# Attention of a graph network: the gate products moved to the turn of the iteration, the small maxima steps in fewer VectorE instructions

## The diff under test

The second products of the gates move from visits 8 and 10 to visits 13 and 15, gate_turn from 0 to 4, gate_first from 3 to 8; silu moves from ScalarE's visit 6 to 11 and tanh into the next iteration, at visits 2 and 3, with the store of the gates behind it. The load of the gather's indices is issued as soon as the gathers of that half have landed. The running maxima `run` and `top` lie side by side, so that one instruction makes both ends; the carry is kept in `around` itself; the keep factor is formed by three products in PSUM from ready tables (`taken`, `joint`) and copied once. The first visit's addition becomes a product of all heads with keep and then the same addition as for other visits.

```diff
             link.run(dve.tensor_tensor(same[:, :, :], dst_f[:, :, :], prev_f[:, :, :], ALU.is_equal))
             link.run(dve.tensor_copy(same0[:, :], same[:, :, 0]))
+            dve.tensor_scalar(taken[:, :, :], same0[:, :].unsqueeze(2).broadcast_to([P, NC, H]), -1.0, None, ALU.mult)
+            dve.tensor_scalar(joint[:, :], same0[:, :], -1.0, BIG, ALU.add, ALU.mult)
             link.run(dve.tensor_scalar(same[:, :, :], same[:, :, :], -1.0, BIG, ALU.add, ALU.mult))
             dve.tensor_reduce(alike[:, :], same[:, :, 1:P], AX.X, ALU.min)
...
+        maxima = sb("maxima", [R, 2 * P])
+        run, top = maxima[:, 0:P], maxima[:, P:2 * P]
         ends = sb("ends", [R, 2, U])
-        last = sb("last", [H, 1])
-        carry = sb("carry", [H, U + 1])
         back = sb("back", [H, U + 1])
-        around = sb("around", [H, 2, U])
-        through = sb("through", [H, 2, U])
+        around = sb("around", [H, 2, 2, U + 1])
+        through = sb("through", [H, U])
         spread = sb("spread", [R, 2, U])
         start = sb("start", [R, 2])
...
-        other = sb("other", [P, H])
-        same = sb("same", [P, H])
+        shrink = sb("shrink", [1, H])
         keep = sb("keep", [P, 2, H])
         psP = ps("psP", [P, BANKS, 512])
         psA = ps("psA", [P, 512])
         psE = ps("psE", [P, 512])
...
+         diff_up, weights_up, shrink_up, keep_in, keep_up, weighed, summed, added, linked) = (sem(n) for n in (
              "tiles_up", "hotT_up", "hot_up", "el_turned", "er_up", "ends_up", "ends_in", "around_up", "start_in",
...
@@ -1098,16 +1099,19 @@
 
         @block.sync
         def _(sp):
+            def sources(i, p):
+                sp.dma_start(index[:, p, :], M.src_col[:, bass.ds(i * U, U)]).then_inc(index_up[p], 16)
+
             def tables(i, p):
                 v = i * U
-                sp.dma_start(index[:, p, :], M.src_col[:, bass.ds(v, U)]).then_inc(index_up[p], 16)
                 row = M.local_row[bass.ds(v * P, U * P)].rearrange("(o n) -> o n", o=1)
                 sp.dma_start(local_b[:, p, :], row.broadcast_to([P, U * P])).then_inc(tables_up[p], 16)
                 sp.dma_start(local_c[:, p, :], M.local_col[:, bass.ds(v, U)]).then_inc(tables_up[p], 16)
                 sp.dma_start(apart[:, p, 0:P], M.apart[bass.ds(v * H, R), :]).then_inc(tables_up[p], 16)
-                for out, table, w in ((whole, M.whole, U), (alike, M.alike, U), (goes_on, M.goes_on, U + 1)):
+                for out, table, w in ((whole, M.whole, U), (alike, M.alike, U), (joint, M.joint, U + 1)):
                     line = table[bass.ds(v, w)].rearrange("(o n) -> o n", o=1)
                     sp.dma_start(out[:, p, :], line.broadcast_to([H, w])).then_inc(tables_up[p], 16)
+                sp.dma_start(taken[:, p, :], M.taken[bass.ds(v, 1), :]).then_inc(tables_up[p], 16)
 
             def attributes(i, p):
                 sp.load(blocks, block_r[:, bass.ds(i * U + EARLY[layer - 1] * QUAD, QUAD)])
@@ -1117,8 +1121,10 @@
 
             sp.dma_start(tile_r, M.tile.rearrange("(o n) -> o n", o=1)).then_inc(tiles_up, 16)
             sp.dma_start(block_r, M.block.rearrange("(o n) -> o n", o=1)).then_inc(tiles_up, 16)
-            tables(0, 0)
-            tables(1, 1)
+            for p in range(2):
+                sources(p, p)
+            for p in range(2):
+                tables(p, p)
             V1_d, b1_d, V2_d, b2_d = gates
             blocks = [sp.alloc_register(f"sp{layer}_block{v}") for v in range(QUAD)]
...
@@ -1153,7 +1159,8 @@
                 i = j * 2 + p
 
                 sp.wait_ge(gathered[p], j * (16 * U) + 16 * U)
-                sp.wait_ge(shrunk_up, i + 1)
+                sources(i + 2, p)
+                sp.wait_ge(keep_in, i + 1)
                 sp.wait_ge(hot_up, 4 * i + 4)
                 tables(i + 2, p)
...
@@ -1227,14 +1234,17 @@
                 pe.matmul(ends_p, K.head_of[:, :], ends[:, :, :], start=True, stop=True).then_inc(ends_in, 1)
                 yield
                 hold(pe, around_up, i + 1, passed_pe)
-                pe.matmul(start_p, K.rows_of[:, :], around[:, :, :], start=True, stop=True).then_inc(start_in, 1)
+                pe.matmul(start_p, K.rows_of[:, :], around[:, p, :, 0:U], start=True, stop=True).then_inc(start_in, 1)
                 yield
                 hold(pe, top_up, i + 1, passed_pe)
                 pe.transpose(top_p, top[:, :], K.ident[0:R, 0:R])
                 pe.transpose(old_p, start[:, 0:1], K.ident[0:R, 0:R]).then_inc(top_turned, 1)
                 yield
-                hold(pe, shrunk_up, i + 1, passed_pe)
-                pe.matmul(keep_p, K.ones[:, :], shrink[:, :], start=True, stop=True).then_inc(keep_in, 1)
+                hold(pe, shrink_up, i + 1, passed_pe)
+                pe.wait_ge(hot_up, 4 * i + 1)
+                pe.matmul(keep_p, K.ones[:, :], K.every[0:1, 0:H], start=True, stop=False)
+                pe.matmul(keep_p, hot[0:1, p, 0, :], taken[:, p, :], start=False, stop=False)
+                pe.matmul(keep_p, hot[0:1, p, 0, :], shrink[:, :], start=False, stop=True).then_inc(keep_in, 1)
                 yield
 
             def sums(i, p, u):
@@ -1277,6 +1287,8 @@
             pe.wait_ge(tiles_up, 32)
             pe.wait_ge(ready, 1)
             pe.wait_ge(gate_weights_up, 80)
+            for c in range(2):
+                pe.matmul(psH[:, c, :], ones_wide[:, :], b2_wide[:, 0:1].broadcast_to([P, 512]), start=True, stop=True).then_inc(gate_in, 1)
             for _ in prepare(0, 0, 0):
                 pass
 
@@ -1288,14 +1300,14 @@
                     pe.wait_ge(hot_up, 4 * i + 4)
                     for u in range(U):
                         sums(i, p, u)
-                        if u == 0:
+                        if u == 4:
                             gate_turn(i, p, j)
-                        if u == 3:
+                        if u == 8:
                             gate_first(i)
-                        if u in (8, 10):
-                            gate_second(i, (u - 8) // 2)
                         if u in after:
                             next(steps, None)
+                        if u in (13, 15):
+                            gate_second(i, (u - 13) // 2)
                     for _ in steps:
                         pass
 
@@ -1303,7 +1315,7 @@
         def _(act):
             def weights(i, p):
                 act.wait_ge(diff_up, i + 1)
-                act.activation(shrink[:, 0:H], old[:, 2, :], ACT.Exp).then_inc(shrink_up, 1)
+                act.activation(shrink[:, :], old[:, 2, :], ACT.Exp).then_inc(shrink_up, 1)
                 act.activation(el_of(p), diff[:, :], ACT.Exp).then_inc(weights_up, 1)
 
             def silus(i):
@@ -1315,16 +1327,16 @@
                     ins.then_inc(gate_hidden_up, 1)
 
             def tanh(i, p, j, c):
+
                 if c == 0:
-                    act.wait_ge(gate_stored[p], j * 16 + 16)
+                    act.wait_ge(gate_stored[1 - p], j * 16 + 16)
                 act.wait_ge(gate_in, 2 * i + c + 1)
-                act.activation(gate[:, p, 2 * c:2 * c + 2, :].rearrange("p v f -> p (v f)"), psH[:, c, :], ACT.Tanh, scale=0.5)\
+                act.activation(gate[:, 1 - p, 2 * c:2 * c + 2, :].rearrange("p v f -> p (v f)"), psH[:, c, :], ACT.Tanh, scale=0.5)\
                     .then_inc(gates_up, 1)
 
             act.wait_ge(gate_weights_up, 80)
-            act.sem_inc(gates_up, 2)
             for p in range(2):
-                act.sem_inc(gate_stored[p], 16)
+                act.sem_inc(gate_stored[p], 16 * p + 16)
             weights(0, 0)
             with act.Fori(0, NI // 2) as j:
                 for p in range(2):
@@ -1335,17 +1347,18 @@
                             row = G[:, p, u, h * HW:h * HW + D]
                             ins = act.activation(row, row, ACT.Copy, scale=G[:, p, u, h * HW + D:h * HW + HW])
                         ins.then_inc(weighed, 1)
-                        if u == 6:
+                        if u in (2, 3):
+                            tanh(i, p, j, u - 2)
+                        if u == OWN - 1:
                             silus(i)
-                        if u >= OWN - 2:
-                            tanh(i, p, j, u - (OWN - 2))
-                        if u == OWN - 1:
                             weights(i + 1, 1 - p)
+            for c in range(2):
+                tanh(NI, 0, NI // 2, c)
 
         @block.vector
         def _(dve):
             regs = [dve.alloc_register(f"dve{layer}_tile{u}") for u in range(U)]
-            LINKS = 16
+            LINKS = 12
 
             def one_hot(p, j):
 
@@ -1362,26 +1375,22 @@
                 dve.wait_ge(tables_up[p], j * (16 * TABLES) + 16 * TABLES)
                 dve.tensor_scalar(hotT[:, :, :].rearrange("p u e -> p (u e)"), local_b[:, p, :], K.row[:, 0:1], None, ALU.is_equal)\
                     .then_inc(hotT_up, 1)
-
-
```

(87 more changed lines are left out.)

## The computation

```python
def gat_conv(h, src, dst, W, al, ar, residual):
    feat = (h @ W).reshape(N, H, D)
    el = jnp.sum(feat * al, axis=-1)
    er = jnp.sum(feat * ar, axis=-1)
    e = jax.nn.leaky_relu(el[src] + er[dst], NEG_SLOPE)
    emax = jax.ops.segment_max(e, dst, num_segments=N)
    ex = jnp.exp(e - emax[dst])
    denom = jax.ops.segment_sum(ex, dst, num_segments=N)
    a = ex / denom[dst]
    msg = feat[src] * a[:, :, None]
    rst = jax.ops.segment_sum(msg, dst, num_segments=N)
...
h = gat_conv(features, src, dst, W1, al1, ar1, residual=False)
h = gat_conv(h, src, dst, W2, al2, ar2, residual=True)
...
gate = jax.nn.sigmoid(jax.nn.silu(rbf @ W1 + b1) @ W2 + b2)
msg = gate * h[src]
aggr = jax.ops.segment_sum(msg, dst, num_segments=h.shape[0])
```

## Where the time went without the edit

| | before |
|---|---|
| time, median of 3 (lowest to highest) | 8252.82 us (8249.03 to 8266.1) |
| the profiled execution: its own time, its span | 8247.37 us, 8245.6 us |
| TensorE (PE) busy | 6258.0 us, 76% |
| VectorE (DVE) busy | 5844.3 us, 71% |
| ScalarE (ACT) busy | 4573.5 us, 55% |
| GpSimd (POOL) busy | 5376.0 us, 65% |
| mean granted clock of TensorE | 0.896 |

### One profiled run, no edit

The page is one execution under the profiler, slowest core; times in us unless marked ns, Lnnn a source line. Parts: engine busy times, 40 slices in busy tenths (PEclk is TensorE's granted clock), DMA queues, the critical chain, the costliest instruction groups (busy, mean ns, idle before and its releaser), DMA issues. The chain is left out here.

```text
span 8245.6 us, 163743 instructions
## 1 busy us (share of the span) xinstructions
PE 6258.0 (76%) x31396; PEld 4445.5 (54%) x31397; DVE 5844.3 (71%) x16890; ACT 4573.5 (55%) x14214; POOL 5376.0 (65%) x5301
## 2 busy tenths in 40 slices
PE   0578888888888758888888888506888888888879
PEld 0445555555555545555555555305666666666668
DVE  4577777777777767777777777786666666666633
ACT  0467777777777547777777787652222222222222
POOL 1277777777777467777777777517777777777721
PEclk9888888888888879889898888758999999999989
DMA  3555655555655545555555555565555555555533
GB/s 63 160 154 174 177 173 172 172 170 173 175 170 159 153 141 154 153 152 155 155 153 154 152 158 150 162 192 157 161 155 161 156 158 156 162 157 158 157 116 108
DMA packets 814276, 1285.12 MB, mean 156 GB/s; under 512 B 458724, under 2 KB 548632, under 8 KB 812634
## 3 DMA queue, kind: packets, MB, share of 16 engines
q0 software_dynamic: 266736, 753.44, 33.4%
q1 hardware_dynamic: 547402, 531.03, 20.0%
q10 hardware_dynamic: 80, 0.02, 0.0%
HBM read 1088.41 MB, written 248.31 MB: 162 GB/s over the span
## 5 line engine op out<-in xcount | busy, mean ns | idle before, releaser
L1197 POOL DMA_INDIRECT attend_G<-table,attend_index x3392 | 3486.5, 1028 | 1276.2 <-issue 838.2
L1246 PE MATMUL attend_psP<-attend_G,attend_hot 128*128 128x260 f32 x6656 | 2334.0, 458 | 219.8 <-DVE attend_hot L1355 111.9
L1336 ACT ACTIVATE attend_G<-attend_G 128x64 f32<-128x64 f32 x9984 | 2447.9, 339 | 6.8
L1742 POOL DMA_INDIRECT messages_G<-h,messages_index x1696 | 1735.0, 1023 | 572.4 <-issue 438.4
L1246 PEld LDWEIGHTS attend_psP<-attend_G,attend_hot 128*128 128x128 f32 x6656 | 1230.3, 214 | 742.9 <-DVE all_acc L1449 305.1
L1449 DVE TENSOR_TENSOR all_acc<-all_acc,attend_psP 128x260 f32 x3120 | 1307.0, 419 | 249.6 <-PE attend_psP L1246 133.6
L1796 PE MATMUL messages_psP<-messages_G,messages_hot 128*128 128x256 f32 x3328 | 881.4, 394 | 97.9 <-DVE all_acc L1895 96.8
L1274 PE MATMUL attend_psH<-attend_V,attend_hidden 128*128 128x256 f32 x3328 | 865.5, 390 | 0.0
L1833 ACT ACTIVATE messages_gate<-messages_psG 128x512 f32<-128x512 f32 x416 | 248.4, 597 | 1090.3 <-PE messages_psG L1788 1090.3
L1788 PE MATMUL messages_psG<-messages_W,messages_hidden 128*128 128x256 f32 x3328 | 846.1, 384 | 0.0
L1895 DVE TENSOR_TENSOR all_acc<-all_acc,messages_psP 128x256 f32 x1664 | 694.8, 418 | 205.7 <-DVE messages_G L1877 85.7
(11 more groups left out here) (254 smaller groups left out, 8107.2 us busy)
## 6 DMA issues: line engine op xcount, KB each, us to landing
attend_local_b<-local_row SPq DMA_DIRECT2D x212, 512.0 KB
gates<-attend_gate SPq DMA_DIRECT2D x212, 512.0 KB
messages_early<-gates SPq DMA_DIRECT2D x212, 512.0 KB
attend_G<-table,attend_index POOLq DMA_INDIRECT x3392
attr<-in_edge_attr_dram SPq DMA_DIRECT2D x96, 512.0 KB, 6.1
attend_rbf<-attr SPq DMA_DIRECT2D x848, 32.0 KB
messages_G<-h,messages_index POOLq DMA_INDIRECT x1696
messages_rbf<-attr SPq DMA_DIRECT2D x848, 32.0 KB
```

The lines of the kernel that those rows point to most:

```text
L1197: pool.indirect_dma_start(G[:, p, u, :], None, M.table, bass.IndirectOffsetOnAxis(index[:, p, u:u + 1], 0))\
L1246: pe.matmul(psP[:, u % BANKS, 0:ROW], hot[:, p, u, :], G[:, p, u, :], start=True, stop=True).then_inc(summed, 1)
L1336: ins = act.activation(row, row, ACT.Copy, scale=G[:, p, u, h * HW + D:h * HW + HW])
L1742: pool.indirect_dma_start(G[:, p, u, :], None, M.h3, bass.IndirectOffsetOnAxis(index[:, p, u:u + 1], 0))\
```

## Forecast, written ahead of the run

GpSimd's gathers were taken to bound each attention iteration at 21.4 us: 0.8 us off the 22.2 us mean, times 208, is 166 us, giving 8087 us. With 10 us put for smaller effects, it predicted 8075 us, range 7985 to 8200.

## On the chip

The kernel now needs 6.9% more time.

| | before | after |
|---|---|---|
| time, median of 4 (lowest to highest) | 8250.92 us (8246.82 to 8266.1) | 8828.04 us (8819.63 to 8833.73) |
| ratio after to before, with its 95% interval | | 1.0695 (1.0677 to 1.0714) |
| VectorE busy | 5844.3 us | 5604.0 us |
| GpSimd busy | 5376.0 us | 5306.3 us |
| mean granted clock of TensorE | 0.896 | 0.856 |

A forecast was written before the change was run, and what follows sets the result against it.

The forecast's parts named there:

- The index load is issued earlier: In the attention, gather indices load sooner; GpSimd's index wait, 74.1 us in that window, is among effects put at 10 us.
- The change removes both waits: Per attention iteration, ScalarE's 3.7 us for second matmuls ahead of tanh and TensorE's 2.5 us for turned attributes both go.
- GpSimd comes next, at 21.4 us: In the attention, 16 gathers of 1.02 us plus about 0.32 us issue each limit the iteration, whose mean was 22.2 us.
- TensorE should keep its clock: In the attention, TensorE should hold its clock better than the first window's 0.87; no separate time gain given.
- VectorE loses 1.9 us of each iteration: In each attention iteration, VectorE drops nine small instructions of about 213 ns, 1.9 us of its roughly 17 us.
- The strongest way to the slower side: At ScalarE's turn, tanh may need a third 1.3 us table load; iterations 1 us longer, 8460 us; slower had chance 0.09.

## Afterwards

### Why the prediction was wrong

The forecast was 8075 us, faster, and the kernel took 8828 us, 7% slower than before. The main cause is the move of the gates' steps: it alone, with nothing else of the change, gave 8854 us (1.0719, 1.0697 to 1.0741), and the rest of the change without it 8327 us (1.0068, 1.0043 to 1.0092). Three parts of the 577 us can be told apart, with the changes made one after the other: 215 us came back when the load of the gathers' indices was put ahead of the store of the gates, another 237 us when TensorE also did both second products behind the keep products of visit 15, and 125 us remained. The two halves of the change do not add up: the gates alone cost 587 us, the rest alone 60 us, and both together 577 us. Behind the moved gates the part with fewer VectorE instructions costs nothing that can be told from noise.

**"The index load is issued earlier": wrong, and the costliest step.** The diff does take the index load out of the tables and puts it ahead of the other waits of its turn. But SyncE works in order, and what stands ahead of that turn is the store of the gates, which waits for tanh; the same diff moves tanh into the next iteration. In the traced iteration the second tanh ended at 2017.04 us, the store was issued at 2017.23 us and the load 1.6 us behind it, at 2018.86 us, and GpSimd waited until 2025.37 us for it; over the attention its waits for the index rose from 74.1 to 585.8 us. With the load moved ahead of the store they were 9.5 us. The Trainium skill, page "DMA: Bandwidth & Descriptors", section "Anatomy of one DMA — SWDGE (gpsimd) path", states that DMA engines don't wait on semaphores, any wait being held on the issuing sequencer before dispatch. The trace agrees: a transfer that needed nothing of tanh had to wait for it, by its place in SyncE's program alone.

**"The change removes both waits": true of the rows, false of the time.** ScalarE's wait at tanh fell from 736.5 to 64.9 us and TensorE's 486.9 us for the turned attributes went. But ScalarE then waited 1015.2 us for the first products at silu (192.0 us before) and 503.4 us for VectorE's differences at the exponentials (68.8 us before): of these three waits 997 us before and 1584 us after. The step took a wait's length for the gain, without asking what would end last once the wait was gone. ScalarE was busy for 55% of the span, and its wait was where its slack lay.

**"GpSimd comes next, at 21.4 us": the limit was never reached.** The iteration took 25.1 us. GpSimd's rows gave a bound from below for the period, and the sum took it as the new period. What set the longer period, as the trace reads, was a loop through several engines: index, gathers, transpose, maxima, weights, sums, tanh, index. One link of it, the index load behind the store, was tested by the 215 us that came back when it was cut. What bounds the kernels with the index ahead, at some 24 us, may be several such loops of nearly one length; no run measures them. With the first gate products moved ahead of the transpose, the wait for gathered rows went from 248.4 to 36.7 us, and the time changed by 9 us, which is within the noise. With VectorE's copy of the keep factor put two additions later, its wait there fell from 523.2 to 51.7 us, and the kernel took 59 us longer, with 774.8 us of waiting for gathered rows. With two of sixteen gathers left out, three executions took 11 us less and one 196 us less. Only TensorE's order at the turn moved every execution by much.

**"TensorE should keep its clock": wrong, and worth little.** The mean granted clock fell from 0.896 to 0.856. In the kernel after, the 5.38 us without work ahead of the transpose are followed by half clock (1.2 GHz) until 2034 us, and with the index ahead, where TensorE's single waits at visits 3 to 5 are only 0.4 to 1.1 us, some 10 us at half clock follow too (2021 to 2031 us). The kernel before had such stretches as well, one of them from 2023.7 to 2030.2 us, reached in a wait of 2.94 us for the turned attributes. The Trainium skill, page "TensorE: Matmul & The Clock Gate", section "HAM oscillation — how this bites in real kernels", describes a loop that waits for transfers in each turn and is throttled anew in each. The trace shows that pattern, but the net price found is small: idle products in those visits raised the clock from 0.79 to 0.86 in a window of the first layer, whose iterations got 0.3 us longer, and from 0.79 to 0.88 in one of the second, whose iterations got 0.6 us shorter, and gave 31 us back in all.

**"VectorE loses 1.9 us of each iteration": smaller, and no gain.** Its busy time fell by 240 us, 1.2 us for each of 208 iterations, and this part alone made the kernel 60 us slower. The first addition in two pieces is not the reason: its instructions take 0.85 us of VectorE in each iteration, as the four of the kernel before did. VectorE waits for others (271.6 us for the first sum of the iterations in the kernel before, 274.9 us after), and fewer instructions on it shortened nothing.

**The strongest way to the slower side** was right in direction only. It named a third table load and 8460 us. The table loads stayed at two for an iteration (390 in 195 iterations). ScalarE did come to the exponentials in time: it waited there for VectorE's differences, 503.4 us.

What stays open: why the order of TensorE at the turn is worth 237 us. The sums of visits 14 and 15 and the keep products come earlier with it, and GpSimd waits 300 us less for the sums; no run separates the sums from the keep products. What the last 125 us are, and why the part with fewer VectorE instructions costs 60 us where the gates stand at their old places and nothing where they are moved, was not tested either. And the three parts were measured in one order only; in another, they may divide otherwise.

### What to carry to other kernels

When a step moves into the next iteration, follow everything that stands behind its consumers in program order, the queue of transfers first: a load issued in order behind a store inherits all the waits of the store. A long wait on an engine with slack is no gain to be had; take the chain of several engines around the iteration, write its links with their times, and see whether the move shortens it. Where several loops have almost one length, taking away the wait that the trace shows may only bring up the next one, so a bound of one engine is no forecast of the period.

### What was not expected of the hardware

One and the same loop ran at two speeds within one execution, which no run explains: with two gathers left out, 22.2 us for each iteration at a granted clock of 0.86 in the first layer, 23.8 us at 0.78 in the second (the second layer lacks the copies of attributes), and over four executions 8428 us once and 8613 to 8617 us three times. With all gathers the two layers took 23.9 and 24.0 us. The gathers' landing time also weighs in a loop: in the kernel after, GpSimd was done with the last gather of a set at 2047.6 us, and the transpose that needs its rows began at 2052.6 us. The index load, too, took 6.5 us from its issue until GpSimd went on.
